# A graph layer's edge stage: records turned two tiles ahead, x loaded already turned, the exponential first on ScalarE, two weighings ahead of the scores, column sums in another bank

### What does this kernel compute?

```python
xn = _layernorm(x)
h = (xn @ W.T).reshape(n, 8, 32)
enc = relu(edge_attr @ edge_W.T + edge_b)                  # 3 numbers of each edge
alpha = <h[src], a_src> + <h[dst], a_dst> + sum(enc * h[dst])
alpha = where(alpha >= 0, alpha, 0.2 * alpha)
ex = exp(alpha - segment_max(alpha, dst)[dst])
out = segment_sum(h[src] * ex / segment_sum(ex, dst)[dst], dst) + bias
q, k, v = split(xn @ W_qkv + b_qkv)                        # linear attention over all nodes
q2 = (q*q)/sum, normalized by row; k2 = (k*k)/sum, normalized by column
kv = k2.T @ v;  mix = (v + q2 @ kv / sqrt(n)) @ W_out + b_out
x = x + out + mix;  x = x + MoE(layernorm(x))              # 8 experts, the best 2 of each node
```

### Which lines change?

- In phase 1 `xT` gets four buffers instead of two and is stored to HBM as `xtd`; in the edge stage it is loaded with `xnd`, so L918 and L1054 fall away.
- PE turns the records of tile t+2 in tile t: `first_two` (encode 0 and 1 of t+1) is now PE's first work of a tile, the eight transposes stand behind it, the ninth goes to another bank (`RT9`) behind `oo_ready`. ACT copies them behind the exponential (`turned`, `turned_last`).
- `sums(t-1)` moves from a tile's end to ahead of its collections; its column sums go to the bank of the collections, start afresh each tile, and DVE adds them to `cols` in `finish`.
- PE's tile order: encode 0, 1; transposes; `sums`; collect 0, 1; encode 2; `project`; then encode k and collect k-1 in turn. Before: transposes; encode 0, 1; the turning of xn; `project`; encode 2; collect 0, 1; encode 3 and so on; `sums`.
- A small matmul (`mark`, semaphore `summed`) behind a tile's last collection takes the place of `acc_done`.
- DVE runs weigh 0, weigh 1, score 0, score 1; before it ran score 0, weigh 0, weigh 1, score 1. On ACT the exponential comes ahead of the record copies.

The diff, cut to its core:

```diff
                             sp.wait_ge(xn_ready, t + 1)
                             sp.dma_start(xnd[t * P:t * P + P, :], xn[:, t % 4, :]).then_inc(st_xn[t % 4], 16)
+                            sp.wait_ge(xt_ready, t + 1)
+                            sp.dma_start(xtd[t * P:t * P + P, :], xT[:, t % 4, :]).then_inc(st_xt[t % 4], 16)
...
-                QK, GP, CP = bank[4], bank[7], bank[6][:, 300:304]
+                QK, GP = bank[4], bank[7]
+                RT9, CP, MARK = bank[5].bitcast(BF16)[:, 2 * C:2 * C + P], bank[5][:, 324:328], bank[5][:, 332:333]
...
                         def load(t, b):
+                            sp.dma_start(xTe[:, b, :], xtd[bass.ds(t * P, P), :]).then_inc(ld_xn[b], 16)
                             sp.dma_start(xrow[:, b, :], xnd[bass.ds(t * P, P), :]).then_inc(ld_xn[b], 16)
...
                                     gate(pool, ld_h[1 - b], rows_upto(pool, t - 1), passed)
-                                    gate(pool, rec_turned, 2 * t, passed)
+                                    gate(pool, rec9_ready, t, passed)
...
+                        def mark(t):
+                            pe.matmul(MARK, ident[:], ones[:, 0:1], start=True, stop=True,
+                                      skip_group_check=True).then_inc(summed, 1)
...
-                            mm.then_inc(z_ready, 1)
+                            if k == 1:
+                                mm.then_inc(z_ready, 2)
+                            elif k > 1:
+                                mm.then_inc(z_ready, 1)
...
                             n, before = groups_of(pe, t), 0 if is_at(t, 0) else groups_before(pe, t)
-                            after(pe, sq_done, t)
+                            ends = is_last(t) or is_at(t, NT - 2)
                             if not is_last(t):
                                 nn, upto = groups_of(pe, t + 1), groups_before(pe, t + 1)
-                                turn(t + 1, 1 - b)
-                                after(pe, rec_ready, 2 * t + 3)
-                                for k in range(2):
-                                    encode(1 - b, k, upto)
-                                turn_last(t + 1, 1 - b)
-                            transposed(t, b)
-                            project(t)
+                                first_two(t + 1, 1 - b, upto)
+                            after(pe, sq_done, t)
+                            if not ends:
+                                turn(t + 2, b)
+                            after(pe, oo_ready, t)
+                            if not is_last(t):
+                                after(pe, rec9_ready, t + 2)
+                            if not ends:
+                                turn_last(t + 2, b)
+                            if not is_at(t, 0):
+                                sums(t - 1, 1 - b, P)
+                            for k in range(2):
+                                collect(b, k, before, is_last(t))
                             if not is_last(t):
                                 with pe.If(nn > 2):
                                     encode(1 - b, 2, upto)
-                            after(pe, oo_ready, t)
-                            for k in range(2):
-                                collect(b, k, before)
+                            if not ends:
+                                after(pe, rec_ready, t + 3)
+                            project(t, b)
...
-                            if not is_at(t, 0):
-                                sums(t - 1, 1 - b, P)
+                            mark(t)
...
-                            if not is_last(t):
-                                if not is_at(t, 0):
-                                    after(act, z_ready, groups_before(act, t))
-                                turned(t + 1, 1 - b)
                             after(act, al_ready, t + 1)
-                            after(act, g_mm, t - 1)
                             act.activation(pr[:, 0:CAP * HEADS], al[:, b, 0:CAP * HEADS], ACT.Exp).then_inc(exp_ready, 1)
...
-                            after(act, xt_mm, t + 1)
-                            act.copy(xTe[:], QK[:, 0:C]).then_inc(xte_ready, 1)
                             if not is_at(t, 0):
                                 scaled(t - 1)
+                                if not is_last(t):
+                                    turned_last(t + 1, 1 - b)
+                            if not (is_last(t) or is_at(t, NT - 2)):
+                                turned(t + 2, b)
                             squares(t)
...
-                            after(v, acc_done, upto)
+                            after(v, summed, t + 3)
+                            if not is_at(t, 0):
+                                v.tensor_tensor(cols[:, 0:4], cols[:, 0:4], CP, ALU.add)
...
-                                finish(t - 1, 1 - b, before)
-                            if not is_last(t):
-                                after(v, ld_hd[1 - b], 8 * (t + b) + 16)
-                                score(1 - b, 0, upto)
+                                finish(t - 1, 1 - b)
                             after(v, exp_ready, t + 1)
                             weigh(b, 0, before)
...
                             if not is_last(t):
-                                score(1 - b, 1, upto)
+                                after(v, ld_hd[1 - b], 8 * (t + b) + 16)
+                                for k in range(2):
+                                    score(1 - b, k, upto)
```

More of the change, by code:

```diff
@@ L290, in gps_kernel @@
                 st_xn = recycled([f"st_xn{i}" for i in range(4)], hs)
+                st_xt = recycled([f"st_xt{i}" for i in range(4)], hs)
                 XT = [bank[0][:, 0:C], bank[3][:, 0:C]]
@@ L888, in turn @@
                             after(pe, ld_rec[b], 8 * (t - b) + 16)
-                            after(pe, rec_ready, 2 * t)
+                            after(pe, rec_ready, t)
                             for k in range(GMAX - 1):
@@ L912, in collect, with project @@
                                                start=(k == 0 and s == 0), stop=False, skip_group_check=True)
[L913 to L917, removed]
-                                mm = pe.transpose(QK[:, P * o:P * o + P], xrow[:, b, P * o:P * o + P], ident[:])
-                            mm.then_inc(xt_mm, 1)
-                        def project(t):
-                            after(pe, xte_ready, t + 1)
+                            if last:
+                                mm.then_inc(last_done, 1)
+                        def project(t, b):
+                            after(pe, ld_xn[b], 16 * (t - b) + 32)
                             pe.matmul(QK[:], pick[0:32, :], bq3[0:32, :, :].rearrange("p a c -> p (a c)"), start=True, stop=False,
@@ L983, in tile @@
                                 both(3)
-                            if not is_at(t, 0):
-                                sums(t - 1, 1 - b, P)
+                            mark(t)
                         pe.wait_ge(zero_ready, 1)
                         zeros = prod[:, 0, :, :].rearrange("p s c -> p (s c)")
-                        pe.matmul(GP[:], zeros[:, 0:P], zeros[:, 0:2 * C], start=True, stop=False, skip_group_check=True)
-                        pe.matmul(CP, zeros[:, 0:P], zeros[:, 0:4], start=True, stop=False,
+                        pe.matmul(GP[:], zeros[:, 0:P], zeros[:, 0:2 * C], start=True, stop=False,
                                   skip_group_check=True).then_inc(zero_ready, 1)
                         turn(0, 0)
-                        pe.wait_ge(rec_ready, 1)
                         turn_last(0, 0)
-                        for k in range(2):
-                            encode(0, k, None)
+                        mark(-2)
+                        first_two(0, 0, None)
                         n0 = groups_of(pe, 0)
@@ L1000, in _ @@
                                 encode(0, k, None)
-                        steps(pe, NT, tile)
+                        turn(1, 1)
+                        pe.wait_ge(rec9_ready, 1)
+                        turn_last(1, 1)
+                        mark(-1)
+                        steps(pe, NT, tile, tail=1)
+                        after(pe, oo_ready, NT)
                         sums(NT - 1, (NT - 1) % 2, LAST)
@@ L1065, in _ @@
                         turned(0, 0)
+                        turned_last(0, 0)
+                        turned(1, 1)
+                        turned_last(1, 1)
                         steps(act, NT, tile, tail=1)
@@ L1093, in score, with weigh @@
                                             AX.X, ALU.add).then_inc(red_done, 1)
-                        def weigh(b, k, before):
-                            if k >= MR:
-                                after(v, acc_done, before + k - MR + 1)
+                        def weigh(b, k, before, last=False):
+                            if last and k >= MR:
+                                after(v, last_done, k - MR + 1)
```

(2 more changed lines are left out.)

64 lines of the change are left out of this document (39 added, 25 removed).

### Where does the old version spend its time?

One profiled execution on the slowest core, in us unless ns is written; L12 is line 12 of the kernel. 1 busy time (PEld: TensorE's weight loads), 2 busy tenths in 40 slices (PEclk: granted clock), 3 DMA queues, 4 the chain that ended last, 5 costly groups with the idle time before them and its releaser, 6 DMA issues. The chain is left out here.

```text
span 3101.8 us, 34268 instructions
## 1 busy us (share of the span) xinstructions
PE 2040.1 (66%) x8548; PEld 1527.9 (49%) x8606; DVE 1504.8 (49%) x3056; ACT 597.1 (19%) x1553; POOL 1266.2 (41%) x1251
## 2 busy tenths in 40 slices
PE   5893556555455555555555545665569999999996
PEld 3571333333233433333333323444458888888885
DVE  7854556565566655564565555666521121121121
ACT  3541111111111111110111000133222222222221
POOL 5165454545454555555555454214421222122221
PEclk8996676767667777666777777777679999999998
DMA  7463333333333333333333332155322222222224
GB/s 254 137 214 101 93 94 88 97 86 98 88 91 88 88 95 95 93 94 89 93 99 85 85 97 81 44 168 181 115 77 62 62 48 64 46 37 62 62 35 106
DMA packets 170257, 293.97 MB, mean 95 GB/s; under 512 B 30330, under 2 KB 128740, under 8 KB 169380
## 3 DMA queue, kind: packets, MB, share of 16 engines
q0 software_dynamic: 71312, 179.36, 22.4%
q1 hardware_dynamic: 83468, 87.27, 9.1%
q10 hardware_dynamic: 15368, 26.22, 2.6%
HBM read 217.79 MB, written 81.35 MB: 96 GB/s over the span
## 5 line engine op out<-in xcount | busy, mean ns | idle before, releaser
L837 POOL DMA_INDIRECT hbuf<-table,recb x847 | 807.5, 953 | 661.2 <-issue 489.1
L1088 DVE SCALAR_TENSOR_TENSOR prod<-psum,hd 128x1024 f32<-128x1024 f32 x230 | 281.1, 1222 | 494.0 <-PE psum L902 298.4
L911 PE MATMUL psum<-msg,ident 128*128 128x256 f32 x1840 | 461.5, 403 | 72.6 <-DVE msg L1099 71.7
L911 PEld LDWEIGHTS psum<-msg,ident 128*128 128x128 f32 x1840 | 373.2, 205 | 166.4 <-DVE msg L1099 91.7
L902 PE MATMUL psum<-ew,recT 128*128 128x512 bf16 x403 | 166.5, 518 | 438.1 <-ACT recT L1020 300.9
L1538 POOL DMA_INDIRECT acc<-yo,id_now x104 | 161.4, 1552 | 644.9 <-DVE yo L1811 605.8
L1601 PE MATMUL psum<-f_xT,fw 128*128 128x256 f32 x1664 | 385.5, 391 | 32.6 <-ACT hT L1652 16.6
L1611 PE MATMUL psum<-fw,hT 128*128 128x256 f32 x1664 | 367.8, 379 | 0.0
L1601 PEld LDWEIGHTS psum<-f_xT,fw 128*128 128x128 f32 x1664 | 325.9, 197 | 84.9 <-issue 19.1
L1611 PEld LDWEIGHTS psum<-fw,hT 128*128 128x128 f32 x1664 | 312.1, 190 | 40.3
L902 PEld LDWEIGHTS psum<-ew,recT 128*128 128x128 bf16 x460 | 51.2, 122 | 542.3 <-ACT recT L1020 309.8
(11 more groups left out here) (325 smaller groups left out, 2358.5 us busy)
## 6 DMA issues: line engine op xcount, KB each, us to landing
xr<-xs SPq DMA_DIRECT2D x53, 260.0 KB, 2.7
hbuf<-table,recb POOLq DMA_INDIRECT x847
fw<-in_w ACTq DMA_DIRECT2D x12, 1024.0 KB, 7.2
table<-tab SPq DMA_DIRECT2D x49, 136.0 KB
hd<-hperm ACTq DMA_DIRECT2D x49, 136.0 KB
recs<-rec ACTq DMA_DIRECT2D x3, 2216.0 KB
xnd<-xn SPq DMA_DIRECT2D x49, 128.0 KB
xrow<-xnd SPq DMA_DIRECT2D x49, 128.0 KB
```

Of the source, the lines that this page charges most:

```text
L837: pool.indirect_dma_start(hbuf[:, b, s, :], None, table, bass.IndirectOffsetOnAxis(ap=rec_i[:, b, s, REC // 2 - 1:REC // 2], axis=0)).then ...
L911: mm = pe.matmul(AC[:, 0:C], ident[:], msg[:, k % MR, s, :], start=(k == 0 and s == 0), stop=False, skip_group_check=True)
L1088: v.scalar_tensor_tensor(out=prod[:, k % 2, :, :], in0=Z[k % 2], scalar=0.0, in1=bc(hd[:, b, 0:C], 1, GS), op0=ALU.max, op1=ALU.mult).then ...
```

### What were the times without the change?

| | us |
|---|---|
| profiled execution | 3103.55, span 3101.8 |
| median of three runs | 3095.66 |
| phase 1 | 0 to 253.1 |
| edge stage | 253.1 to 2010.3 |
| the rest | 2010.3 to 3101.8 |
| DVE busy / PE busy / POOL busy / ACT busy in the edge stage | 1027.74 / 959.52 / 901.66 / 213.65 |

### What did the forecast say?

The prediction took DVE's waits in the edge stage, where completions come late while gathers stream, as the bound. Its terms summed to -180 us, from 3103.55 to 2924, and 8 less as a median: 2915 us, range 2800 to 3020.

### What happened to the run time?

Run time went down by 3.5%.

The changed kernel takes **2981.76 us** (median of 10 runs, 2972.33 to 2992.77), the kernel before 3092.35 us in as many: a ratio of 0.9653, 95% interval 0.9629 to 0.9677. That is some 110 us less, where 180 were forecast; the time lies in the range. The profiled execution took 2979.46 us, its span is 2977.7 us.

What follows compares the result with a forecast made beforehand.

Steps and rivals of the forecast that it cites:

- First score: Edge stage, DVE's wait ahead of a tile's first score: goes, as encodings 0 and 1 become PE's first work; -282 us.
- Exponential: Edge stage, ACT: the exponential no longer stands behind the record copy; -40 us of the weighing's 50.3 us wait.
- Finish: DVE's wait at the finish: +100 us in larger tiles, where it returns in half; -42 us in small ones.
- larger tiles' +100: Half of the larger tiles' 201 us of first-score wait turns up again at the finish; bounds 0 and +201.
- My walk: Step-by-step timing of a five-group tile: no pause of POOL before the second burst, so the finish waits until about 18 us.
- Third score: Third encoding, moved behind `sums` and two collections, delays its score: +50 us, bounds 0 and +485.
- rival C: Third encoding completes inside an unbroken stream; its score waits 10.31 us in each of 27 larger tiles: 3144 us, chance 0.12.
- Fourth and later scores: Fourth encoding, now behind `project`, makes its score wait about 0.5 us in 43 tiles: +20 us, bounds 0 and +189.
- Additions: 48 small additions on DVE, priced at 0.202 us each: +10 us, bounds +5 to +20.
- own signs: Edge stage: a five-group tile still taking 36 us would prove the forecast wrong; third scores should wait 1 to 3 us.
- Rival A: Completions are late only for the code's reasons, so the finish's 144.6 us go too: 2673 us, chance 0.13.

Runs made afterwards that it cites:

- e1: The changed kernel, but POOL starts a tile's first burst of gathers only when the third encoding of the tile before is known done: ratio 0.9722.
- e11: The changed kernel with each gather replaced by two register reads on POOL and a plain load of neighbouring rows: 3084.18 us, beside 3050.25 for the kernel before.

### Why the prediction came out as it did

- **First score: right in the main.** -282 forecast, -242 measured. **Exponential: right**, -40 against -42.
- **Finish: wrong.** The larger tiles' +100 did not come, and the small tiles kept less of their wait: 144.6 became 66.3, -78 in place of +58. My walk made POOL's pause vanish. It didn't: in the tile above the burst at 1143.11 follows a pause of 2.92 us, and the finish comes without a wait. That the third score's wait lengthens the tile and so brings the pause back is my reading; e1, where that wait went and the finish's came, agrees with it.
- **Third score: the step that failed.** +50 forecast, +352 measured (99 to 450). I priced it by the fourth encoding's place in PE's order, and for that place the price was about right: without gathers it is 69 us in all. But I let half of the larger tiles spend the burst's end at the finish. They spend it at the third score: 22 of the 27 wait 10.8 to 24.6 us, above the 10.31 of the earlier trace rows that was my bound for a tile. It was rival C's mechanism, and the kernel is faster nevertheless, as the first score's wait was the same wait in another place.
- **Fourth and later scores: wrong in sign.** +20 forecast, -102 measured (68 and 34 to 0.6): behind a third score that waited out the burst all else is ready, which I had said of rival C alone.
- **Additions: right.** 48 of 158 ns; phase 1 none.

These make -242 - 42 - 78 + 352 - 102 + 8 = -104 of the stage's -119.5; most of the rest are small differences, 6 us of waits under 0.15 us and 8 us of DVE's other work. In the larger tiles the change replaced one wait for the end of a burst by another, 657.5 to 640.4 us in those of five groups. In the small tiles, too, the first score's wait (81 to 26 us) went to the third score (14 to 93); what they gained is mostly the finish's. That one score that waits out a burst leaves the finish in time would explain it, as in the larger tiles, but no run shows it for the small ones.

That the time lies in the range is in good part luck: against the forecast the first and the third score came out 40 and 302 us dearer, the finish and the later scores 136 and 122 us cheaper. By the prediction's own signs its mechanism was wrong: a tile of five groups still takes 35.6 us, and third scores wait 8 us and more. What held is its reading that late completions need a stream that has run for a while: of the change's PE results that end in the first 4 us of a burst 74 of 97 are counted within 0.5 us, of the 128 that end more than 8 us into one none.

Rival A had a rule for it. The Trainium skill states in "SBUF — State Buffer", § Who interferes with whom, that DMA doesn't contend with compute engines and that PE waits on nobody. With plain loads the runs agree: 0.04 us from encoding to score. With indirect gathers they differ: 12.4 us in the tile above, and the measurement decides. The rule is one on SBUF's ports, and no run here shows that a port is what holds PE up.

### What carries over to other kernels?

Ask of a wait not only what ends it but what else would have ended at the same moment: where several engines' waits end together with a burst of gathers, moving one of them makes the next one wait. Here it helped to hold each of POOL's two bursts until a PE result that another engine needs was counted, which two lines did, and only both of them. And an idle total does not name a cause: the row's distance from the producer's end to the consumer's start does, 0.04 us in e11 and 12.4 in the change, at totals of 606 and 450 us.

### What did the runs show of the hardware that I had not expected?

While POOL issued indirect gathers of 0.95 us, 1.25 us apart, PE's results reached DVE and ACT late: a third score of the change up to 23.7 us after the recorded end of its encoding, and in the 32 waits of 2 us and more 2.0 to 7.4 us behind POOL's last issue ahead of it (median 4.6). Their semaphores were counted late, and PE itself stood idle ahead of matmuls that wait for nothing: 118 gaps of 198 us in all in the change, none in the kernels with plain loads, with register reads or without gathers. Gathers of 64 bytes a row instead of 1088, or of 64 rows instead of 128, did the same; plain loads of as many bytes from the same queue did not, nor did register reads on POOL.
